# A graph kernel's edge counting: its column offsets packed two to a register word and loaded once per window

### Which function is being tuned?

```python
def layer0(h):   # the aggregate goes over src, dst
    aggr = segment_sum(h[src], dst)
    return relu(batch_norm(aggr @ W_rel + b_rel + h @ W_root))
def layer1(h):   # mean over neighbours, twice
    agg = segment_sum(h[src], dst) * inv_deg
    ...
def layer2(h):   # attention
    e = leaky_relu(xs[src] + xd[dst]); alpha = segment_softmax(e . att, dst)
    return gelu(layernorm(segment_sum(xs[src] * alpha, dst) + bias + h))
def layer3(h):   # a matrix per edge type, twice
    return relu(segment_sum((h @ W[r])[type, src], dst) + h @ SW + b)
```

### What was edited?

The places are made as 16-bit numbers, two in one 32-bit word, so an epoch has 10 words. All epochs' words are written to memory as one row and read back into one SBUF partition. TensorE's sequencer loads the 40 words of the next four epochs at once, in two loads of 20, behind the last step of a window; a place is taken out of its word with a remainder or a division by 65,536. The first epoch is loaded from the tile itself, and epochs 0 to 3 from the row behind it. The three segment tables are stored in seven parts of 128 rows, one part of each behind windows 3 to 9.

```diff
--- before.py
+++ after.py
@@ -5,6 +5,7 @@
 
 F32 = mybir.dt.float32
 I32 = mybir.dt.int32
+I16 = mybir.dt.int16
 F16 = mybir.dt.float16
 B16 = mybir.dt.bfloat16
 ALU = mybir.AluOpType
@@ -52,14 +53,14 @@
 STEPS = EPOCHS * STEPS_OF
 QUARTER = STEPS // 4
 GROUP = 4
-FEW = 8
+WORDS = SLOTS // 2
 WINDOWS = EPOCHS // GROUP
 SPANNED = GROUP * STEPS_OF + 1
 CHUNK = 112
 CHUNKS = 7
 DST = CHUNK * WD
 BLOCKS = CHUNK * CHUNKS
-assert (WINDOWS - 1) * GROUP * STEPS_OF - (ET - 1) >= CHUNK and RELU_FROM + NT <= EPOCHS
+assert (WINDOWS - 1) * GROUP * STEPS_OF - (ET - 1) >= CHUNK and GROUP * (4 + KT) <= RELU_FROM and RELU_FROM + NT <= EPOCHS
 assert EPOCHS % GROUP == 0 and STEPS % 4 == 0 and STEPS >= ET + BLOCKS - 1 and KT * P >= BLOCKS
 BEGUN = ((0, 4), (0, KT), (0, KT), (0, KT))
 HELD = ((0, 4), (0, KT), (0, KT), (3, KT))
@@ -193,6 +194,7 @@
         xs_t, xd_t = dram("xs_t", [NP, RW]), dram("xd_t", [W, RW])
         rel_t = [dram(f"rel_table{j}", [R * NP, P]) for j in (0, 1)]
         rel_tile = dram("rel_tile", [KT * P, P], F16)
+        reg_row = dram("reg_row", [1, EPOCHS * WORDS], I32)
         step_row = dram("step_row", [1, STEPS + 1 + EPOCHS], F16)
         seg_tile = dram("seg_tile", [KT * P, SEG])
         piece_t = dram("piece_t", [HEADS, PT * P // 2, 4])
@@ -220,11 +222,13 @@
         cells = tmp(dense, "edge_cell", [P, EPOCHS, SLOTS], F16)
         iota_lo = tmp(dense, "iota_lo", [P, P, STEPS_OF], F16)
         iota_cell = tmp(dense, "iota_cell", [P, CELLS, 2], F16)
-        steprow = tmp(dense, "steprow", [EPOCHS, 32], I32)
+        stepwords = tmp(dense, "step_words", [EPOCHS, 16], I32)
+        steprow = stepwords[:, :].bitcast(I16)
         dstf = invdeg[:, 4 * P:(4 + KT) * P].rearrange("p (k e) -> p k e", e=P)
         relf = invdeg[:, (4 + KT) * P:(4 + 2 * KT) * P].bitcast(F16)[:, 0:KT * P].rearrange("p (k e) -> p k e", e=P)
         twice = invdeg[:, (4 + 2 * KT) * P:(4 + 3 * KT) * P].rearrange("p (k e) -> p k e", e=P)
         seg = H[:, :, :].rearrange("p t d -> p (t d)")[:, 0:KT * 3 * P].rearrange("p (k a e) -> p k a e", k=KT, a=3)
+        regrow = tmp(dense, "regrow", [1, EPOCHS * WORDS], I32)
         epochrow = tmp(dense, "epochrow", [1, WINDOWS, 16], I32)
         windowrow = tmp(dense, "windowrow", [1, WINDOWS], I32)
         early = ExitStack()
@@ -463,6 +467,11 @@
                 V.did(V.after().tensor_copy(windowrow[:, :], b0w[:, :, 0]))
                 windowed = V.did(V.after().tensor_tensor(epochrow[0:1, :, 0:GROUP], b0w,
                                                          b0w[:, :, 0:1].to_broadcast([1, WINDOWS, GROUP]), ALU.subtract))
+        s_regs = Dma(sem("s_register_row"))
+        nc.sync.wait_ge(*stepped)
+        regged = s_regs.did(nc.sync.dma_start(reg_row.rearrange("a (e k) -> (a e) k", k=WORDS), stepwords[:, 0:WORDS]))
+        nc.sync.wait_ge(*regged)
+        regged = s_regs.did(nc.sync.dma_start(regrow[:, :], reg_row))
         T.need(idn, s_raw.now(), lod[2])
         for j, n in enumerate(raw):
             tw = T.did(nc.tensor.transpose(pb[4][:, j * P:(j + 1) * P], wraw[n], ident[:, :]))
@@ -747,16 +756,23 @@
                 if e == SHIFT_AT:
                     first_norm["shift"] = rows_shift(0, NT, (root_n, 1))
 
-        def places_of(e, lo, hi):
-            place = nc.values_load_multi_w_load_instructions(
-                steprow[e:e + 1, lo:hi], engines=(ENG.PE,), min_val=0, max_val=(SPANNED - 1) * CELLS,
-                skip_runtime_bounds_check_because="made on the chip from counts")[1]
-            return [nc.s_assert_within(v, 0, 2048 - CELLS, skip_runtime_bounds_check_because="made on the chip")
-                    for v in place[:STEPS_OF - lo]] + list(place[STEPS_OF - lo:])
+        def places_of(words):
+            loaded = nc.values_load_multi_w_load_instructions(
+                words, engines=(ENG.PE,), min_val=0, max_val=0x7fffffff,
+                skip_runtime_bounds_check_because="two places made on the chip from counts")[1]
+            places = []
+            for v in loaded:
+                places += [v % 0x10000, v // 0x10000]
+            return [nc.s_assert_within(v, 0, (SPANNED - 1) * CELLS if k % SLOTS == STEPS_OF else 2048 - CELLS,
+                                       skip_runtime_bounds_check_because="made on the chip") for k, v in enumerate(places)]
+
+        def places_of_epochs(first, stop):
+            places = places_of(regrow[0:1, first * WORDS:stop * WORDS])
+            return {e: places[(e - first) * SLOTS:(e - first + 1) * SLOTS] for e in range(first, stop)}
 
         def count_edges():
             T.need(stepped)
-            place = {0: places_of(0, 0, SLOTS)}
+            place = {0: places_of(stepwords[0:1, 0:WORDS])}
             T.need(celled[3], A.now())
             for e in range(EPOCHS):
                 half = sums[:, (e % 2) * 2048:(e % 2 + 1) * 2048]
@@ -768,17 +784,15 @@
                 nc.tensor.wait_ge(ehot_n, e + 1)
                 places = place.pop(e)
                 for k in range(STEPS_OF):
-                    if e % GROUP == 2 and k == FEW:
-                        places = places + places_of(e, FEW, SLOTS)
                     m = nc.tensor.matmul(half[:, bass.ds(places[k], CELLS)], hot_lo[e % 2][:, :, k], hot_cell[e % 2][:, k // 2, :, k % 2],
                                          start=False, stop=False)
                 m.then_inc(estep_n, 1)
                 for j in range(1 if e else 0, 4):
                     m = nc.tensor.matmul(half[:, j * 512:j * 512 + 1], zeros[:, 0:P], zeros[:, 0:1], start=False, stop=True)
                 if e == 0:
-                    place.update({1: places_of(1, 0, SLOTS), 2: places_of(2, 0, FEW)})
-                if e % GROUP == 2:
-                    place[e + 1] = places_of(e + 1, 0, SLOTS)
+                    T.need(regged)
+                    place.update(places_of_epochs(0, 2))
+                    place.update(places_of_epochs(2, GROUP))
                 if e:
                     nc.tensor.wait_ge(eout_n, e)
                     m = nc.tensor.matmul(half[:, 0:CELLS], ident[:, :],
@@ -786,8 +800,8 @@
                                      start=False, stop=True)
                 m.then_inc(ebuilt_n, 1)
                 if e + 1 < EPOCHS and e % GROUP == GROUP - 1:
-                    place.update((n, places_of(n, 0, SLOTS)) for n in (e + 1, e + 2))
-                    place[e + 3] = places_of(e + 3, 0, FEW)
+                    place.update(places_of_epochs(e + 1, e + 3))
+                    place.update(places_of_epochs(e + 3, e + 5))
 
         def move_out():
             A.need(windowed, celled[3])
@@ -831,10 +845,11 @@
                 nc.sync.dma_start(adj[:, bass.ds(first, SPANNED * CELLS)], filled[w % 2][:, :]).then_inc(s_adj, 16)
                 if w == 3:
                     nc.sync.wait_ge(*relled)
-                    s_seg.did(nc.sync.dma_start(rel_tile.rearrange("(k p) e -> p k e", p=P), relf))
-                    s_seg.did(nc.sync.dma_start(seg_tile[:, 3 * P:SEG].rearrange("(k p) s -> p k s", p=P), twice))
-                    s_seg.did(nc.sync.dma_start(seg_tile[:, 0:3 * P].rearrange("(k p) s -> p k s", p=P),
-                                                seg[:, :, :, :].rearrange("p k a e -> p k (a e)")))
+                if 3 <= w < 3 + KT:
+                    rows = slice((w - 3) * P, (w - 2) * P)
+                    s_seg.did(nc.sync.dma_start(rel_tile[rows, :], relf[:, w - 3, :]))
+                    s_seg.did(nc.sync.dma_start(seg_tile[rows, 3 * P:SEG], twice[:, w - 3, :]))
+                    s_seg.did(nc.sync.dma_start(seg_tile[rows, 0:3 * P], seg[:, w - 3, :, :].rearrange("p a e -> p (a e)")))
 
         def load_chunk(c, b, *marks):
             for mark in marks:
```

### Where does the old version spend its time?

One profiled execution on the slowest core, in us unless ns is written; L12 is line 12 of the kernel. 1 busy time (PEld: TensorE's weight loads), 2 busy tenths in 40 slices (PEclk: granted clock), 3 DMA queues, 4 the chain that ended last, 5 costly groups with the idle time before them and its releaser, 6 DMA issues.

```text
span 4198.7 us, 42410 instructions
## 1 busy us (share of the span) xinstructions
PE 3033.3 (72%) x12147; PEld 1985.2 (47%) x12147; DVE 1903.7 (45%) x4160; ACT 713.2 (17%) x1945; POOL 2354.3 (56%) x2464
## 2 busy tenths in 40 slices
PE   6677889997888888887476666666677666666666
PEld 4555445554656656665243333333344333334334
DVE  6555675558889889897621111111122111111112
ACT  4344010002434434344300000000010000000000
POOL 3000000006777777775257777777775777777776
PEclk8777899998999989898665555555566555555555
DMA  4554745545444454553132222212233221211222
GB/s 178 209 217 199 321 192 225 216 167 132 118 112 116 114 111 119 111 119 83 42 126 53 53 52 53 53 52 53 53 100 112 53 53 52 53 53 53 53 53 64
DMA packets 237155, 456.14 MB, mean 109 GB/s; under 512 B 64259, under 2 KB 184001, under 8 KB 231816
## 3 DMA queue, kind: packets, MB, share of 16 engines
q1 hardware_dynamic: 159144, 291.46, 19.5%
q0 software_dynamic: 77792, 161.98, 15.6%
HBM read 336.69 MB, written 116.52 MB: 108 GB/s over the span
## 4 chain that ended last, share of the span: by engine, by line
PE 30%; DMA 27%; POOL 23%; issue 14%; DVE 4%; ACT 1%; SPq 0%; ACTq 0%; DVEq 0%; POOLq 0%
DMA edge_buffers<-rel_table,relidx 25%; POOL round_buffers L1209 15%; PE sums L872 9%; PE sums L661 8%; POOL edge_buffers L633 8%; PE sums L773 3%; PE sums L766 3%; PE sums L1699 2%; PE sums L784 1%; DMA adj<-adj_window 0%; DVE logits L1408 0%; PE sums L1253 0%; DMA adj_chunk<-adj 0%; DVE positive L1405 0%; PE sums L1331 0%
## 5 line engine op out<-in xcount | busy, mean ns | idle before, releaser
L633 POOL DMA_INDIRECT edge_buffers<-rel_table,relidx x1612 | 1529.5, 949 | 584.6 <-PE sums L661 415.1
L661 PE MATMUL sums<-edge_buffers 128*128 128x128 f32 x3224 | 1250.2, 494 | 748.7 <-DMA edge_buffers<-rel_table,relidx 744.8
L661 PEld LDWEIGHTS sums<-edge_buffers 128*128 128x128 f32 x3224 | 799.3, 309 | 1202.6 <-issue 1201.8
L1209 POOL DMA_INDIRECT round_buffers<-xs_t,srcs x806 | 763.7, 948 | 571.5 <-DMA xd_t<-round_buffers 326.1
L644 DVE TENSOR_SCALAR edge_buffers<-iota,rel 128x128 f32<-128x128 f32 x1612 | 334.4, 298 | 1639.2 <-PE sums L661 1639.2
L690 ACT ACTIVATE trio<-sums,c_L_b 128x256 f32<-128x256 f32 (+1 forms) x16 | 8.0, 500 | 2014.1 <-PE sums L665 2014.1
L1022 POOL IOTA trio<- 128x806 int32 x1 | 0.8, 805 | 566.1 <-ACT H L576 566.1
L1253 PE MATMUL sums<-round_buffers,ident 128*128 128x408 f32 x620 | 278.5, 533 | 25.8 <-DMA round_buffers<-xs_t,srcs 22.2
L1256 PEld LDWEIGHTS sums<-round_buffers 128*128 128x128 f32 x1612 | 244.1, 198 | 75.9 <-issue 65.2
L1353 ACT ACTIVATE trio<-sums 128x128 f32 x806 | 223.8, 278 | 279.1 <-PE sums L1331 205.5
L1331 PE MATMUL sums<-round_buffers 128*128 128x128 f32 x1612 | 243.0, 301 | 4.0 <-issue 2.0
(11 more groups left out here) (326 smaller groups left out, 2871.0 us busy)
## 6 DMA issues: line engine op xcount, KB each, us to landing
chunk_and_window<-adj SPq DMA_DIRECT2D x10, 5600.0 KB, 16.2
round_buffers<-xd_t SPq DMA_DIRECT2D x806, 68.0 KB
adj_chunk<-adj SPq DMA_DIRECT2D x9, 5600.0 KB, 16.0
adj<-adj_window SPq DMA_DIRECT2D x11, 3850.0 KB, 12.4
adj<-chunk_and_window SPq DMA_DIRECT2D x10, 3850.0 KB, 12.5
edge_buffers<-rel_table,relidx POOLq DMA_INDIRECT x1612, 2.5
rel_table<-table_stages SPq DMA_DIRECT2D x50, 512.0 KB, 2.6
round_buffers<-xs_t,srcs POOLq DMA_INDIRECT x806
```

Source lines behind the costliest of these rows:

```text
L633: nc.gpsimd.indirect_dma_start(slot(t), None, table[:, :], bass.IndirectOffsetOnAxis(ap=index[:, t:t + 1], axis=0)).then_inc(slot_sem(t), 16)
L661: nc.tensor.matmul(sums[:, bass.ds(place[k], P)], slot(t), round_hots(i)[:, k, :], start=False, stop=False).then_inc(summed_n, 1)
L1209: nc.gpsimd.indirect_dma_start(rows[r % RING][:, k * RW:(k + 1) * RW], None, xs_t[:, :], bass.IndirectOffsetOnAxis(ap=srcs[:, t:t + 1], ax ...
```

### How long did it take before?

| | |
|---|---|
| median of 3 runs | 4203.5 us (4201.55 to 4205.0) |
| profiled execution | 4200.03 us, span 4198.7 us |
| PE busy | 3033.3 us (72%) |
| DVE busy | 1903.7 us (45%) |
| ACT busy | 713.2 us (17%) |
| POOL busy | 2354.3 us (56%) |
| first to last start of the steps' matmuls (L773) | 36.5 to 437.2 us |
| steps, comparisons, granted clock | x1596; x84 of each kind; 0.75 from 90 to 440 us |

### What happened to the run time?

Run time went down by 1.1%.

The changed kernel takes 4157.44 us in the median of five runs (4148.9 to 4160.38), the kernel before 4203.5 us (4201.55 to 4205.31): a ratio of 0.9886, with a 95% interval of 0.9874 to 0.9899, or 46 us less. The profiled execution has a span of 4147.6 us, at the low end of those runs.

The account below looks back on a forecast made before the run. The prediction took TensorE to bound the edge counting (36 to 440 us), held by its sequencer's stops to load places. Terms -73.5 + 40 + 3 gave about -30 us, so 4,172 us, range 4,120 to 4,225 us.

Parts of the forecast that it names:

- Step 1: Edge counting, TensorE: stops ahead of the third epoch's ninth step and closing add disappear, 73.5 us together.
- Step 2: Edge counting, TensorE: stop behind the fourth epoch stays near 21.7 us, 40 words replacing 48; register row may add 2-3.
- Step 3: Edge counting: splitting places from words adds a 42 ns register operation to each of 1,596 steps, partly hidden, about 40 us.
- The rival with the dearer split: Edge counting: split costs 80 ns on 1,596 steps, 128 us, hardly hidden; ends near 4,240 us; slower by over 0.2%: 0.21.
- The 62 ns a step in a fast epoch: Edge counting: if 62 ns is the sequencer's own pace, slow epochs (84 ns a step) hide 22 of the split's 42 ns.
- Step 4: Segment tables stored in seven parts: they move no limiting work; no time in the sum.
- rival of 4,120 us: Edge counting: splitting hides wholly and the clock rises with fewer stops, ending near 4,120 us; no chance of its own.

### Why the direction was right and the gain half as large again as predicted

The prediction was 4,172 us, from a sum of about -30 us; measured were 4157.4 us and -46 us (the kernel before took 4203.5). The time lies in the range of 4,120 to 4,225.

**Main cause.** TensorE's sequencer loads the data-dependent columns ("places") into registers, and while it does, TensorE runs dry. The change halves the words (1,680 to some 850), makes 43 loads out of 105, and puts those of later windows at the window's head. For the halving it packs two places to a word and splits them at each step. With one whole place to a word, used by two steps, nothing is split, and the kernel took 4109.5 us, 90.0 below the kernel before; the split puts 44 back. The 105 loads of the kernel before take 163.9 us in its trace, the 43 of the change 58.4.

A good part of that is where the loads stand. The kernel before loaded twelve places in the middle of a window, while the 3.85 MB store of the last window was moving. Such a load took 2.5 to 3.3 us, and 0.86 us when the stores were made tiny. At the head of a window the last store has landed and the next is not issued, and 20 words take 1.36 us every time. With one of its two loads moved by two epochs, into the store, the changed kernel took 4211.4 us, 58 us more with the same loads and words. With the stores made tiny in both kernels, the gap between before and change fell from 46 to 11 us (4147.5 and 4136.3 us). So some 35 us depend on the stores. The other 55 of the 90 us (11 and the split's 44, if the split costs the same with tiny stores) are the fewer words and the fewer stops, which no run separates.

**Step 1, two of three stops disappear, 73.5 us.** Right: the waits ahead of the ninth step and of the closing add, 42.6 and 30.9 us, are gone from the trace. With the loads back at the three old points, and the split in place, the kernel took 4232.4 us, 79 us more than the change by the distances from the kernel before. That run is no clean measure of the stores: its load of ten words took 2.41 us even with no DMA packet moving, for a reason that stays open, which makes up about 34 of the 79 us. The reason given for the step was also thinner than the fact. The prediction took each stop as something that goes when its load goes; that a stop was long because of a transfer on another queue stood in the durations of the loads (587/1390/6004 ns min/median/max), which it had not looked up. Had the 40 words been loaded at a point beside a store, the same change would have made the kernel slower: the version with one load there lies 12 us above the kernel before.

**Step 2, the kept stop stays at 21.7 us.** Wrong in size. The trace of the changed kernel has 55.4 us there. Of these 7.1 are the second epoch's start, which waits for the register row's way through memory and then for two loads; the same place cost 1.8 us before, so the row added about 5 (the prediction had 2 or 3 us). The 48.3 us put down to ScalarE's move of a finished epoch are the two loads of 1.36 us in each of 20 windows. With the loads left out behind the first window (in a kernel with whole places) these waits vanished, and the time fell by 37 us, with most of the register operations gone too. In the kernel before, part of the same load time was listed otherwise, 21.7 us as issue and 19.4 as a wait for ScalarE's move, so 41.1 was the number to start from, not 21.7.

**Step 3, the split costs 40 us.** Nearly right in size, measured at 44 us, but by a wrong count, and so in part by luck. The prediction took the 42 ns operation of the closing adds as something that the steps did not have. The steps had one too, of 44 ns, on all 1,596; the split makes it 84. With whole places and all 1,596 operations kept at 46 ns the kernel took 4109.5 us. What was added is 40 ns a step, 64 us in all, and 20 of them were hidden. The rival with the dearer split guessed the new operation's length well (80 ns), but took it as wholly new, 128 us; by its own terms it would have ended near 4,260 us and not at 4,240, unless 20 us of it were hidden.

The 62 ns a step in a fast epoch were not the sequencer's own pace either, as the prediction supposed. A step needs its register operation, a weight load and a matmul from the sequencer. In the trace before, most of the steps' operations follow each other at 115 to 125 ns, after the change at 155 to 167. At 62 ns TensorE works off what was queued while the zero matmuls ran. Right behind a stop nothing is queued, and there eleven steps took 1.44 us before, 131 ns each, and 1.90 us with the split, 173 ns each (loads at the old points):

```profile
278.70 1.44 PE sums L773 x11
...
253.08 1.90 PE sums L789 x11
```

After the change the queue runs empty within an epoch, so 19 steps take 2.0 to 2.4 us even at the higher clock, where they took 1.17. For the rest of such an epoch the sequencer sets the pace and not TensorE.

The Trainium skill, "TensorE: Matmul & The Clock Gate", section "Wait — 56ns, not 53.3ns?", says that the sequencer spends about 62 ns on a matmul when the instruction isn't decoded in hardware, and that this binds once the array needs less. Here 71 to 83 ns of the 115 to 125 and 155 to 167 are left for weight load and matmul together; no run separates the two, or shows how they are decoded.

**Step 4, the tables in seven parts move nothing.** Right for the total, as far as it can be measured: stored in one piece the kernel took 4157.6 us. In the counting they free two loads of 4.8 us together.

**What the sum lacked.** TensorE's time in the counting can be added up by line, as the traces have it from 30 to 450 us (busy time, mean ns of one, idle time before it). The first four lines are of the kernel before, the others of the changed one: zero matmuls that open an epoch, steps, and the closing adds twice.

```profile
L766 PE MATMUL sums<-zeros 128*128 128x500 f16 x336 | 119.4, 494 | 42.0 <-issue 21.7 <-ACT adj_window L809 15.4 <-ACT chunk_and_window L809 4.0
L773 PE MATMUL sums<-trio 128*128 128x100 f16 x1596 | 147.1, 257 | 42.7 <-issue 42.6
L784 PE MATMUL sums<-adj_window,ident 128*128 x86 | 25.5, 388 | 18.9 <-issue 18.7
L784 PE MATMUL sums<-chunk_and_window,ident 128*128 x80 | 24.8, 405 | 12.5 <-issue 12.2
...
L782 PE MATMUL sums<-zeros 128*128 128x500 f16 x336 | 107.6, 453 | 56.3 <-ACT chunk_and_window L823 24.3 <-ACT adj_window L823 24.0 <-issue 7.1
L787 PE MATMUL sums<-trio 128*128 128x100 f16 x1596 | 175.8, 252 | 0.1
L798 PE MATMUL sums<-adj_window,ident 128*128 x86 | 22.0, 343 | 0.0
L798 PE MATMUL sums<-chunk_and_window,ident 128*128 x80 | 20.5, 343 | 0.0
```

The two stops that went are 73.5 us. The kept one grew by 14.3 us (41.1 to 55.4), and the steps' busy time by 28.7. For these two the prediction had 3 and 40, and the errors of 11 us cancel; the steps' time is also shortened by the clock, which is why it grew by less than the 44 us of the split. The zero matmuls and the closing adds are the same instructions in both kernels, and they are busy for 19.6 us less. That is the term that the sum did not have. With it all four come to 50 of the 52.5 us by which the counting got shorter. It goes with the clock: from 90 to 400 us 0.83 of full speed was granted after the change, from 90 to 440 us 0.75 before, so more of the epochs ran at 2.4 GHz and fewer at 1.2. The prediction had a rising clock only in its rival of 4,120 us, beside a split that costs nothing; the clock rose, and the split was not hidden. That the clock rose because the stops went was not tried by itself.

### What carries over to other kernels?

Look up how long the loads of registers take before putting a price on where they stand: beside a large store the loads here took three to four times as long, so a point in the program where no store is moving is worth looking for, as well as fewer words. Packing two values to a word pays with a longer register operation at each use; count those operations and compare one step's sequencer time with its matmul before choosing it. A wait that a view gives to another engine, at a place where the sequencer also loads registers, is to be checked by leaving the loads out.

### What did the runs show of the hardware?

- A load of registers from SBUF by TensorE's sequencer took 0.33 us for 4 words, 0.60 for 8, 0.86 for 12 and 1.36 for 20 when no store was moving. The Trainium skill, "Runtime: NRT & Kernel Launch", section "The ~15µs preamble/postamble breakdown", has such loads from device memory, at about 1.3 us for a few words; no run here loads from there.
- One load of 10 words, behind the third epoch's steps, took 2.41 us with no DMA packet moving. So words and stores are not all that sets the length, and what else does stays open.
- Beside a store of 3.85 MB 12 words took 2.5 to 3.3 us and 20 words 4.3 to 4.7, and beside the segment tables' store as well up to 6.0 us. A load that began when the store's data had moved, but before it had landed, took its usual 1.39 us. That loads are held while the stores run is shown by moving one into the store and by taking the store away; in which part of the chip was not tried.
- A fused register operation took 44 ns with the address alone and 84 ns with a remainder or a division by 65,536 in it. The steps' operations then followed each other at 155 to 167 ns instead of 115 to 125.
